# A contraction in two 64-row halves, and a ring of four PSUM banks instead of five

**Trace summary.** The page is one execution under the profiler, slowest core; times in us unless marked ns, Lnnn a source line. Parts: engine busy times, 40 slices in busy tenths (PEclk is TensorE's granted clock), DMA queues, the critical chain, the costliest instruction groups (busy, mean ns, idle before and its releaser), DMA issues.

```text
span 1541.0 us, 26196 instructions
## 1 busy us (share of the span) xinstructions
PE 1404.6 (91%) x6072; PEld 1115.1 (72%) x6072; DVE 1190.1 (77%) x3473; ACT 872.7 (57%) x2805; POOL 1043.7 (68%) x958
## 2 busy tenths in 40 slices
PE   0199999999899988999899998999989999999998
PEld 0067777887678766887768876788767877788776
DVE  1089989679895889858897798967989589977980
ACT  1056756457563666546665475645856367745770
POOL 7658868766786748856588666876578675644560
PEclk9999999999999999999999999999999999999999
DMA  9421131111211121111221103111121112110000
GB/s 260 92 76 53 27 94 49 39 47 47 59 48 32 47 74 49 54 28 28 75 55 47 28 27 94 49 41 47 38 63 49 34 46 74 51 44 29 23 1 0
DMA packets 39903, 81.55 MB, mean 53 GB/s; under 512 B 10502, under 2 KB 19056, under 8 KB 39658
## 3 DMA queue, kind: packets, MB, share of 16 engines
q1 hardware_dynamic: 26824, 71.99, 14.9%
q0 software_dynamic: 9984, 2.58, 2.2%
q10 hardware_dynamic: 2928, 5.12, 1.4%
HBM read 74.54 MB, written 8.23 MB: 54 GB/s over the span
## 4 chain that ended last, share of the span: by engine, by line
PE 61%; DVE 9%; POOL 8%; issue 7%; DMA 6%; ACT 6%; SPq 2%; DVEq 0%; ACTq 0%; POOLq 0%
PE p_y L884 13%; PE p_y L887 12%; PE p_y L885 12%; PE p_top L782 10%; DVE sum_y L512 6%; POOL emb L376 4%; DMA ids_sb<-in_ids 3%; ACT scaled_y L604 3%; PE p_cross L768 3%; PE p_x L862 2%; PE p_x L863 2%; PE p_x L864 2%; DVE prod L463 2%; ACT x_diag L613 2%; DMA x_twice<-x0T 2%
## 5 line engine op out<-in xcount | busy, mean ns | idle before, releaser
L604 ACT ACTIVATE scaled_y<-p_y,x0R 128x128 f32<-128x128 f32 x2048 | 582.8, 374 | 383.2 <-PE p_y L887 313.1
L512 DVE SCALAR_TENSOR_TENSOR sum_y<-p_y,x0R,sum_y 128x128 f32<-128x128 f32 x2432 | 672.4, 340 | 114.6 <-PE p_y L887 113.5
L884 PE MATMUL p_y<-w_high,x_high 128*128 128x512 f32 (+1 forms) x1280 | 569.7, 445 | 52.8 <-ACT scaled_y L604 28.3
L887 PE MATMUL p_y<-w_high,x_low 128*128 128x512 f32 (+1 forms) x1280 | 506.4, 396 | 1.9 <-DMA emb<-in_tbl,ids_sb 1.9
L885 PE MATMUL p_y<-w_low,x_high 128*128 128x512 f32 (+1 forms) x1280 | 506.2, 395 | 0.0
L376 POOL DMA_INDIRECT emb<-in_tbl,ids_sb x312 | 317.5, 1017 | 95.0 <-issue 68.2
L884 PEld LDWEIGHTS p_y<-w_high,x_high 128*128 128x128 f32 x1280 | 247.3, 193 | 146.1 <-DVE sum_y L512 42.2
L887 PEld LDWEIGHTS p_y<-w_high,x_low 128*128 128x128 f32 x1280 | 245.6, 192 | 54.8 <-DMA emb<-in_tbl,ids_sb 2.3
L885 PEld LDWEIGHTS p_y<-w_low,x_high 128*128 128x128 f32 x1280 | 248.4, 194 | 50.1 <-issue 0.4
L386 POOL TENSOR_TENSOR scaled_y<-scaled_y 128x512 f32<-128x512 f32 x128 | 167.1, 1305 | 138.6 <-ACT scaled_y L604 137.3
L582 ACT ACTIVATE prod_high<-prod 117x512 fp32r<-117x512 f32 x224 | 143.5, 641 | 189.9 <-DVE prod L463 184.1
(11 more groups left out here) (58 smaller groups left out, 852.3 us busy)
## 6 DMA issues: line engine op xcount, KB each, us to landing
pair_b<-x_twice SPq DMA_DIRECT2D x64, 702.0 KB
pair_a<-x_twice SPq DMA_DIRECT2D x32, 234.0 KB
pair_b<-x_twice SPq DMA_DIRECT2D x32, 234.0 KB
emb<-in_tbl,ids_sb POOLq DMA_INDIRECT x312, 2.5
x_twice<-x0T ACTq DMA_DIRECT2D x32, 156.0 KB
f_fg<-in_L_rec_f SPq DMA_DIRECT2D x2, 760.5 KB
f_gf<-in_L_rec_f SPq DMA_DIRECT2D x2, 760.5 KB
wt<-in_W_top SPq DMA_DIRECT2D x1, 768.0 KB, 17.1
```

The lines of the kernel that those rows point to most:

```text
L512: dve.scalar_tensor_tensor(sum_y[:, u % 2, i, :], p_y[k % YBANKS][:, i * P:(i + 1) * P], x0R[:, UG * g + u, f:f + 1], scaled_y[:, u % 2, 0 ...
L604: last = act.activation(scaled_y[:, u % 2, a, i, :], p_y[k % YBANKS][:, i * P:(i + 1) * P], ACT.Copy, scale=x0R[:, UG * g + u, BF * b + i: ...
L884: pe.matmul(bank, x1_high[:, g % 2, columns], high, start=True, stop=False)
L887: pe.matmul(bank, x1_low[:, g % 2, columns], high, start=False, stop=True).then_inc(y_ready, 1)
```

**Timings so far.**

| | before |
|---|---|
| time, median of 3 runs | 1538.77 us |
| span of the profiled execution | 1541.0 us |
| TensorE matmuls busy | 1404.6 us, 91% |
| TensorE weight loads busy | 1115.1 us, 72% |
| VectorE busy | 1190.1 us, 77% |
| GpSimd busy | 1043.7 us, 68% |
| ScalarE busy | 872.7 us, 57% |
| chain that ended last: TensorE / VectorE / GpSimd / issue / ScalarE | 61% / 9% / 8% / 7% / 6% |

**Reference program.**

```python
xk = x0                                   # 1024 samples, 39 fields, D = 16
for W in (f0, f1, f2):                    # (39*39,128), (128*39,128), (128*39,128)
    z = einsum('bfd,bgd->bfgd', x0, xk).reshape(b, f * g, d)
    xk = einsum('bpd,pm->bmd', z, W)
    outs.append(xk)
z = sum(concatenate(outs, axis=1), axis=-1)          # (1024, 384)
h = relu(concatenate([z, dense_ctx], 1) @ W_top1 + b_top1)
h = relu(h @ W_top2 + b_top2)
y = h @ W_top3
```

**Change tried.** Rows are ordered (sample, d) instead of (d, sample), so that the upper 64 rows of a unit hold its samples 0 to 3 and the lower 64 its samples 4 to 7. The contraction becomes two matmuls of 64 rows and 160 columns, one for each half, into two PSUM banks; x0_diag has room for four samples, and both halves use the same four slots. ScalarE makes 4 masked copies per group instead of 8. The copy out of PSUM reads both banks in one instruction. The bank comes from the layer-2 ring, which has four instead of five.

```diff
-    YBANKS = 5
+    YBANKS = 4
     J = P // D
+    HALVES = 2
+    JH = J // HALVES
+    PH = P // HALVES
...
-        x0_diag = sb("x0_diag", [P, UG, J, FB])
+        x0_diag = sb("x0_diag", [P, UG, JH, FB])
...
-        p_cross = ps("p_cross", [P, N])
+        p_cross = ps("p_cross", [P, HALVES, N])
...
-            dve.reduce_sum(own_sample[:], ident[:].rearrange("p (d j) -> p j d", j=J), AX.X).then_inc(setup_done, 1)
+            dve.reduce_sum(own_sample[:], ident[:].rearrange("p (h j d) -> p j h d", h=HALVES, j=JH), AX.XY).then_inc(setup_done, 1)
...
-                               p_x1[:].rearrange("p (u d j) -> p u j d", d=D, j=J), AX.X).then_inc(parts_ready, 1)
+                               p_x1[:].rearrange("p (u j d) -> p u j d", d=D, j=J), AX.X).then_inc(parts_ready, 1)
...
-                evac(x0T[:].rearrange("f (u d j) -> f d u j", d=D, j=J)[:, DB * k:DB * (k + 1)], tr_x0T(c, k),
+                evac(x0T[:].rearrange("f (u j d) -> f d u j", d=D, j=J)[:, DB * k:DB * (k + 1)], tr_x0T(c, k),
...
-                for j in range(J // 4 * part, J // 4 * (part + 1)):
+                for j in range(JH // 4 * part, JH // 4 * (part + 1)):
                     act.activation(x0_diag[:, :, j, :], x0R[:, UG * g:UG * (g + 1), :], ACT.Copy,
                                    scale=own_sample[:, j:j + 1]).then_inc(diag_ready, 1)
...
-                    act.activation(cross[:, at:at + J, :].rearrange("p b f -> p (b f)"),
-                                   p_cross[:, 0:J * FB], ACT.Copy).then_inc(cross_ready, 1)
+                    act.activation(cross[:, at:at + J, :].rearrange("p (h b) f -> p h (b f)", h=HALVES),
+                                   p_cross[:, :, 0:JH * FB], ACT.Copy).then_inc(cross_ready, 1)
...
-                    pe.matmul(p_cross[:, 0:J * FB], x2T[:, g % 2, u, :],
-                              x0_diag[:, u, :, :].rearrange("p j f -> p (j f)"),
-                              start=True, stop=True).then_inc(cross_summed, 1)
+                    for h in range(HALVES):
+                        rows = slice(PH * h, PH * (h + 1))
+                        last = pe.matmul(p_cross[:, h, 0:JH * FB], x2T[rows, g % 2, u, :],
+                                         x0_diag[rows, u, :, :].rearrange("p j f -> p (j f)"),
+                                         start=True, stop=True)
+                    last.then_inc(cross_summed, 1)
```

More of the change, by code:

```diff
@@ L135, in build_cin_tower @@
         ident = sb("ident", [P, P])
-        own_sample = sb("own_sample", [P, J])
+        own_sample = sb("own_sample", [P, JH])
         own_shift = sb("own_shift", [R1, KK])
@@ L570, in x0R_batch @@
                 wait(act, scaled, ACTS * used)
-                wait(act, diag_ready, J * 2 * (2 * (c - 1) + k + 1))
+                wait(act, diag_ready, JH * 2 * (2 * (c - 1) + k + 1))
                 evac(x0R[:, 8 * k:8 * k + 8, 0:F], tr_x0R(c, k),
@@ L762, in contract @@
                     if u == 0:
-                        pe.wait_ge(diag_ready, value(J * (group(c, g) + 1)))
+                        pe.wait_ge(diag_ready, value(JH * (group(c, g) + 1)))
                     pe.wait_ge(joined, value(JOINS * (n + 1)))
                     wait(pe, cross_ready, n)
-                    pe.matmul(p_cross[:, 0:J * FB], x2T[:, g % 2, u, :],
-                              x0_diag[:, u, :, :].rearrange("p j f -> p (j f)"),
-                              start=True, stop=True).then_inc(cross_summed, 1)
+                    for h in range(HALVES):
[4 more added lines that the diff above has]
+                    last.then_inc(cross_summed, 1)
             def layer3(c, fields):
```

**After the run.** The edit cost 1.0% of the run time.

The changed kernel takes 1554.77 us (median of 4 runs, 1552.32 to 1559.97) against 1539.97 us for the kernel before: ratio 1.010, 95% interval 1.0075 to 1.0125. That is 15 us slower.

What follows compares the result with a forecast made beforehand. The prediction took TensorE, busy 91% of the span, to bound the kernel where the change acts. It summed 1538.8 - 18 - 8 + 30 = 1543 us, 8 times in 10 between 1512 and 1575.

Steps and rivals of the forecast that it cites:

- the contraction: On TensorE, two 64-row halves as four 160-column instructions, of which two overlap: 0.14 us x 128, 18 us less.
- the ring: Layer 2's PSUM banks, four instead of five: TensorE's new waits for VectorE to finish blocks add 30 us.
- the relief of ScalarE: 128 masked copies instead of 256, 94.0 us becoming 47, mostly idle time; scaled blocks leaving earlier give 8 us less.
- its other side: Faster case: VectorE seldom far behind (10 us of new waits), halves overlap fully (34 us): 1507 us; faster by over 0.3%: 0.38.
- the hidden load: Contraction's weight loads on TensorE: expected not to eat all the gain, as eight-instruction batches already go at 0.144 us each.
- one stall of 0.7 us in every two units: TensorE waiting for VectorE's sum loses one block's 0.70 us; over 128 units 45 us, counted as 30.
- a stretch at 600 us: Timeline where the block started at 603.33 waited 1.22 us for VectorE; with four banks the block before would wait, losing 0.70 us.

**Why the forecast was right in direction and wrong in its terms.**

The forecast was 1543 us (slower likelier than faster), made of 18 us less for the contraction, 8 less for ScalarE, and 30 more for the ring. The time is 1554.8 us. Its range, 1512 to 1575, holds that, but the terms do not stand: the contraction came out 28 us dearer than forecast, the ring about 21 us cheaper, and the relief of ScalarE 4 us smaller. That errors of such size left the sum only 12 us off is luck.

**The main cause.** The 15 us are 10 us for the 64-row contraction, plus 8.5 us for the ring of four, less 4 us for the copies that ScalarE no longer makes. They were found one step at a time. With the copies saved and the new row order, but a 128-row contraction and five banks, the kernel took 1536.4 us (before: 1540.1 us beside it); with four banks 1544.8 us; with 64-row halves as well 1554.8 us. Each step is uncertain by 3 to 5 us, by the intervals of the ratios. Another order of the steps shares the sum out otherwise, since the ring and the copies act on each other (below).

**The contraction: the step that failed.** The forecast took the halves as 18 us less: four instructions of 160 columns, of which two overlap, with weight loads that stay hidden. The overlap is even better than that. The four matmuls of one contraction start at 637.025, 637.031, 637.265 and 637.271 us (the trace's single records): both first passes together, then both second passes. With the second half left out, a contraction took TensorE the same time, 1.13 us from the matmul ahead of it to the second one behind it, against 1.14. So the time of two passes is saved and not of one: 0.27 us per contraction by the 0.135 us of a 160-column pass, or 34 us in all. That is the full overlap which the forecast kept for its other side.

What failed is the hidden load, and it failed where 128-row and 64-row matmuls meet. In a run of 128-row matmuls each load starts within 0.01 us of the matmul ahead of it, and a 512-column matmul is followed by the next after 0.23 us. After the last 128-row matmul ahead, though, the first 64-row load starts only at 0.33 us. The load for the second pass starts another 0.11 us later; as a load starts together with the matmul ahead of it, this is taken for the true start of the first pass. So 0.20 us are lost on the way in. Behind the second pass, which would end after 0.135 us, the block's load starts at 0.23 us and the load after it at 0.34 us: 0.20 us lost on the way out, read likewise. (All are medians, from the single records.) The records say the same by their lengths: a matmul whose load was not ahead of it is 0.10 us longer (0.400 us for a first pass, 0.296 for a second). Between the two passes nothing is lost: from the second load to the second pass it is 0.13 us, as over 128 rows. So 0.40 us are lost and 0.27 us saved: 1.14 us against 1.00 us, 0.13 us more, x 128 = 17 us of TensorE.

Of these some 10 us reached the end. From 128-row to 64-row halves, with four banks and four copies in both, the first, second, third and fourth groups of chunks 1 to 7 grew by 3.7, 3.5, 2.4 and 0.1 us in the traces; 28 contractions at 0.13 us are 3.7 us. In the fourth group TensorE waits 3 to 5 us for ScalarE in most chunks, and a delay ahead of such a wait can be lost in it; that it is so was not tested.

It is the 64 rows and not the number of instructions: two 160-column matmuls over 128 rows took 1.01 us and 1539.9 us in all, as the kernel before (1.000, 0.9983 to 1.0018). Why TensorE holds the loads back there no run shows.

The Trainium skill, TensorE: Matmul & The Clock Gate, Part 3 (The mechanism; Measured speedup vs the span model), says that matmuls on different row groups run concurrently, about 4 ns apart. This trace agrees, with 6 ns. The section The mechanism of the Trainium skill's page says that a weight load overlaps with a matmul in flight "only when row_grp differs", but also that a load for the background weight buffer is pulled ahead. For 64-row loads behind a 128-row matmul the trace agrees with the first (no overlap at 637.02). For loads behind matmuls over the same rows it does not: the 128-row load at 635.80 starts with the matmul at 635.80, and the load for the second 64-row pass starts at 637.131, while the first pass is in flight and 0.13 us ahead of the second (637.265).

**The ring: right sign, too large.** The forecast took one stall of 0.7 us in every two units, thinned out to 30 us. With the ring alone shortened the kernel took 1555.4 us, 14 us more. The forecast read its stall from a stretch at 600 us, in the fourth group of a chunk. There, with four banks, the wait moved to the block ahead and shrank from 1.22 to 0.88 us, and the stretch took no longer (14.0 and 13.7 us); the fourth groups of chunks 1 to 7 took 271.7 us before and 271.3 with four banks, though the waits for VectorE in the fourth groups rose from 15 to 31. The loss stands where neither layer 3 nor the small network slows TensorE, in the third group: 257.4 us before and 270.4 with four banks, over the same chunks, 13 of the 14 us. One stretch was taken as typical of all, and it was of the kind that doesn't pay.

**ScalarE's copies: it depends on the ring.** The forecast had 8 us. At five banks the saved copies (with the new row order) gave 4 us, 1536.4 against 1540.1. At four banks they gave about 11: the ring alone took 1555.4 us and the same with four copies, the new order and a 128-row contraction 1544.8 us. The changed kernel with eight copies took 1566.5 us against 1554.8, 12 us with the row order the same on both sides. The third group shows the way: eight masked copies stand just ahead of it in ScalarE's queue, and only four once half of them are saved. Without the other four the blocks before which TensorE waits are emptied sooner, 14 waits for ScalarE become 6, and the third groups lose 9.5 and 9.2 us in these two pairs, 3.5 us at five banks. So the relief mostly gives back what the short ring takes. That is why neither term can be priced alone: with eight copies the ring cost 14 us, with four 8.5.

**What stays open.** With one half left out the kernel was slower than with both (1561.4 against 1554.8 us), though its contraction took the same time in the trace. The traces place the difference in the fourth groups, in longer waits for ScalarE; no run tells why. Nor was the new row order priced by itself: at five banks it may hide a part of what the copies give, since it makes another copy of ScalarE's slower (below).

**What to carry to other kernels.**

Price a matmul by how much later the next one starts, not by its busy time: the contraction's busy time fell by 23 us while it cost TensorE 17 us more. A 64-row pair set between 128-row matmuls saved 0.27 us by running its halves together and lost 0.40 us going in and out. By these two numbers, as an estimate, the four contractions of a group issued in one row would save 0.7 us (4 x 0.27 - 0.40) where they now cost 0.5; no run tried that. Before a bank is taken from a ring, look for the stretch in which the consumers are behind and nothing else holds TensorE up later, and count the stalls there only: here more waits in the fourth groups cost nothing. And expect a relief of the consumer to be worth more once the ring is short: 11 to 12 us with four banks, 4 with five.

**What was not expected of the hardware.**

- The two 64-row matmuls ran at the same time, 6 ns apart, and the second cost at most 0.01 us. Yet with the loads exposed on the way in and out the pair was slower than one 128-row matmul with twice the columns, 0.13 us each time.
- ScalarE's copy of 39x512 that reorders x0's rows became slower when its output's innermost step grew from 1 element to 16: 588 ns before, 1060 ns after, for 28 copies. Nothing else was changed about it but the order in which the output is laid out. It takes 13 us of ScalarE back from the 41 us by which the busy time of the masked copies fell.
